# Writing out the loop over the middle slots, and transposing the state without its staging copy

### Which function is being tuned?

```python
for i in range(6):
    x = attn_layer(shift_tokens(x), Wqkv[i], q_scale[i], k_scale[i], Wo[i]) + x
    x = ffn_layer(shift_tokens(x), ln_g[i], ln_b[i], W1[i], b1[i], W2[i], b2[i]) + x

def attn_layer(x, ...):
    q, k, v = split(x @ Wqkv)          # 128 x 3072 per sequence
    q, k = rotate(l2norm(q) * qs), rotate(l2norm(k) * ksc)
    return local_attention(q, k, v) @ Wo
```

### Which lines change?

The loop over the middle slots becomes a loop of the program that builds the kernel, so all 16 slots of a layer are written out on every engine, and all addresses and counts are constants. The copy into `z_stage`, the tile and its semaphore go. TensorE's transpose reads `z` where it lies; where the copy had waited for the groups of the state to be ready, TensorE waits now, and only in front of the first of the sequences that such a wait covers.

```diff
@@ layer_slots
-            with eng_fori(0, (NB - 4) // 2) as pair:
+            for pair in range((NB - 4) // 2):
                 n = pair * 2 + 2
                 slot(T0 + n, n, 0)
                 slot(T0 + n + 1, n + 1, 1)
@@ TensorE
-            def x_transpose(T, behind=2):
-
-                pe.wait_ge(z_staged, T + 1)
+            def x_transpose(T, n, behind=2, groups=None):
+
+                if groups is not None:
+                    pe.wait_ge(z_ready, groups)
                 pe.wait_ge(tr_evac, T * 4 - behind)
-                pe.transpose(tr_ps[:, 0:128], z_stage[:], ident[:]).then_inc(zt_full, 1)
+                pe.transpose(tr_ps[:, 0:128], z[:, n, :] if isinstance(n, int) else tile_of(z, n), ident[:]).then_inc(zt_full, 1)
...
-                        x_transpose(T + 2)
+                        x_transpose(T + 2, n + 2)
...
-                x_transpose(T, behind=0)
+                x_transpose(T, 0, behind=0, groups=L * NF + (NB - NF + 1))
...
-                x_transpose(T + 1, behind=4)
+                x_transpose(T + 1, 1, behind=4)
@@ VectorE
-            def stage(T, n, groups_done):
-                dve.wait_ge(z_ready, groups_done)
-                dve.wait_ge(zt_full, T)
-                dve.tensor_scalar(z_stage[:], tile_of(z, n), 1.0, None, ALU.mult).then_inc(z_staged, 1)
...
-                    if front_on and not last_front:
-                        stage(T + 2, n + 2, L * 4 + 12)
-                    if front_on:
                         times_cos(T + 1, 2, L - 1)
...
-                stage(T, 0, L * NF + (NB - NF + 1))
...
-                stage(T + 1, 1, L * NF + (NB - NF + 1))
```

More of the change, by code:

```diff
@@ L90, in build @@
         w2 = sb("w2", [128, 3, D])
-        z_stage = sb("z_stage", [128, D])
         x_all = sb("x_all", [128, NT])
@@ L194, in build @@
         param_ready = sem("param_ready")
-        z_staged = sem("z_staged")
         x_split = sem("x_split")
@@ L647, in _ @@
             pe.wait_ge(xv_ready, NB)
-            x_transpose(NB, behind=0)
+            x_transpose(NB, 0, behind=0, groups=1)
             x_values(NB - 1, 1, 3)
@@ L654, in _ @@
                 first_chunk(NB, 1, m, proj_ps)
-            x_transpose(NB + 1, behind=4)
+            x_transpose(NB + 1, 1, behind=4, groups=2)
             qk_transpose(NB, 0, after_x=True)
@@ L1068, in _ @@
             dve.sem_inc(att_ready, 4 * NB)
-            dve.sem_inc(z_staged, NB)
             dve.memset(eps[:], LN_EPS)
@@ L1319, in _ @@
             z_out(0, 2)
-            stage(NB, 0, 1)
             x_add(NB - 2)
@@ L1331, in _ @@
             first_chunk(NB, 2, 0, proj_ps)
-            stage(NB + 1, 1, 2)
             first_chunk(NB, 3, 0, proj_ps)
```

### What did one profiled run look like?

The page is one execution under the profiler, slowest core; times in us unless marked ns, Lnnn a source line. Parts: engine busy times, 40 slices in busy tenths (PEclk is TensorE's granted clock), DMA queues, the critical chain, the costliest instruction groups (busy, mean ns, idle before and its releaser), DMA issues.

```text
span 1880.4 us, 85094 instructions
## 1 busy us (share of the span) xinstructions
PE 1735.8 (92%) x33584; PEld 1367.0 (73%) x33584; DVE 1622.8 (86%) x3868; ACT 1379.9 (73%) x3701; POOL 1329.8 (71%) x1226
## 2 busy tenths in 40 slices
PE   5999789999999998899998999998899998899997
PEld 3455467777777887787786778787787877777776
DVE  5788789999599998699996799996799995899995
ACT  3788668777677876678786677776677776677775
POOL 3555578788388887588885678884788883788882
PEclk9899899999999999999999999999999999999999
DMA  5000011111121111211111211110211110211111
GB/s 132 6 6 4 19 60 36 45 34 36 33 72 35 34 45 25 68 49 34 34 37 33 69 36 43 37 35 24 80 37 34 39 42 24 70 40 40 34 36 49
DMA packets 59088, 77.47 MB, mean 41 GB/s; under 512 B 16608, under 2 KB 31674, under 8 KB 57914
## 3 DMA queue, kind: packets, MB, share of 16 engines
q1 hardware_dynamic: 58938, 75.36, 15.2%
HBM read 22.63 MB, written 1.05 MB: 13 GB/s over the span
## 4 chain that ended last, share of the span: by engine, by line
PE 46%; DVE 28%; issue 13%; ACT 7%; POOL 5%; DVEq 1%; SPq 1%; DMA 0%; ACTq 0%; POOLq 0%
DVE by_sin L1088 8%; PE y_ps L524 8%; DVE by_cos L1088 7%; PE tr_ps L465 5%; PE proj_ps L455 5%; DVE sumsq L1100 5%; PE s_ps L476 5%; PE pv_ps L506 4%; PE s_ps L698 3%; ACT square L817 3%; PE proj_ps L457 3%; PE proj_ps L456 3%; POOL p_sb L1534 2%; PE proj_ps L684 2%; DVE z_stage L1294 1%
## 5 line engine op out<-in xcount | busy, mean ns | idle before, releaser
L1510 POOL TENSOR_TENSOR qk<-by_cos,by_sin 128x512 f32<-128x512 f32 x388 | 497.3, 1282 | 196.5 <-DVE by_sin L1088 196.4
L1517 POOL TENSOR_TENSOR qk<-qk,inv_norm 128x512 f32<-128x512 f32 x388 | 404.7, 1044 | 72.8 <-ACT inv_norm L823 59.6
L1088 DVE TENSOR_TENSOR by_cos<-proj_ps,tab 128x512 f32<-128x512 f32 x364 | 246.4, 677 | 43.2 <-ACT square L817 41.9
L455 PE MATMUL proj_ps<-w_hi,x_hi 128*128 128x512 f32 x546 | 261.0, 478 | 20.7 <-DVE by_sin L1088 18.3
L817 ACT ACTIVATE square<-proj_ps 128x512 f32<-128x512 f32 x364 | 216.8, 596 | 65.3 <-PE proj_ps L457 56.3
L1100 DVE TENSOR_REDUCE sumsq<-square 128x8 f32<-128x512 f32 x388 | 257.9, 665 | 0.0
L465 PE MATMUL tr_ps<-ident,qk 128*128 128x128 f32 x1544 | 239.8, 278 | 18.3 <-ACT x_hi L811 10.5
L1088 DVE TENSOR_TENSOR by_sin<-proj_ps,tab 128x512 f32<-128x512 f32 x364 | 247.0, 679 | 0.0
L1523 POOL TENSOR_TENSOR s_sb<-s_sb,row_max 128x512 f32<-128x512 f32 x192 | 207.2, 1079 | 42.5 <-DVE row_max L1119 41.0
L829 ACT ACTIVATE k_T<-tr_ps 128x512 f32<-128x512 f32 x193 | 115.4, 598 | 157.0 <-PE tr_ps L465 157.0
L465 PEld LDWEIGHTS tr_ps<-ident,qk 128*128 128x128 f32 x1544 | 177.5, 145 | 63.8 <-POOL qk L1517 46.6
(11 more groups left out here) (173 smaller groups left out, 4167.6 us busy)
## 6 DMA issues: line engine op xcount, KB each, us to landing
arena<-v SPq DMA_DIRECT2D x388, 130.0 KB
w_raw<-in_L_ffn_Wqkv SPq DMA_DIRECT2D x7, 1536.0 KB, 6.6
wo<-in_L_ffn_Wo SPq DMA_DIRECT2D x7, 512.0 KB, 4.0
w_raw<-in_L_ffn_W SPq DMA_DIRECT2D x7, 341.0 KB, 6.0
c_in<-in_ctx SPq DMA_DIRECT2D x16, 64.0 KB, 1.8
xn<-in_fside_BxS SPq DMA_DIRECT2D x1, 1024.0 KB, 6.7
out<-z SPq DMA_DIRECT2D x4, 256.0 KB, 3.1
w<-in_L_ffn_W SPq DMA_DIRECT2D x12, 64.0 KB
```

Source lines behind the costliest of these rows:

```text
L455: pe.matmul(ps[:], x_hi[:], w_hi[:, col], start=True, stop=False)
L1088: return dve.tensor_tensor(dst[:, c % 2, :].rearrange("p (h d) -> p h d", d=DH), ps, tb, ALU.mult)
L1510: pool.tensor_tensor(heads(qk[:, c, :]), heads(by_cos[:, c % 2, :]), heads(by_sin[:, c % 2, :])[:, :, ::-1, :], ALU.add).then_inc(qk_added, 1)
L1517: pool.tensor_tensor(ap, ap, inv_norm[:, c, :].unsqueeze(2).to_broadcast([128, 8, DH]), ALU.mult).then_inc(qk_ready, 1)
```

### How fast was the old version?

| | |
|---|---|
| median of 3 runs | 1879.1 us (1877.21 to 1880.45) |
| the profiled execution's own time | 1882.15 us |
| its span in the profile | 1880.4 us |
| granted TensorE clock, mean | 0.988 of full speed |
| PE (TensorE matmul) busy | 1735.8 us, 92% |
| PEld (TensorE weight load) busy | 1367.0 us, 73% |
| DVE (VectorE) busy | 1622.8 us, 86% |
| ACT (ScalarE) busy | 1379.9 us, 73% |
| POOL (GpSimd) busy | 1329.8 us, 71% |
| instructions fetched, two queues | 108 packets, 1.77 MB and 42 packets, 0.34 MB |

### What happened to the run time?

Faster: a run takes 0.7% less time than it did.

The changed kernel takes 1865.31 us (median of 4 runs, 1862.49 to 1866.28) against 1879.78 us before (4 runs, 1877.21 to 1882.34): a ratio of 0.993, 95% interval 0.9908 to 0.9952. It is faster, by 14.5 us; 26 us were forecast. The time lies within the range that was given, 1826 to 1885 us, and 12 us above the likeliest case of 1853 us.

What follows compares the result with a forecast made beforehand. The prediction took a ring through VectorE, TensorE and ScalarE, holding the copy, to bound the loop slots, then TensorE alone. It took 1879 less 33 gained, plus 8 for code stops, and predicted 1853 us, range 1826 to 1885.

Steps and rivals of the forecast that it cites:

- the ring that sets the slot: Loop slots, 72 of 96: time goes round VectorE, TensorE, ScalarE, VectorE; the z_stage copy holds 0.66 us of it.
- TensorE is full and sets the pace: Fifth projection in loop slots: some 0.35 us of the 0.59 us gap is a real stop; without it TensorE limits.
- The middle slots gain 0.35 to 0.45 us each: 72 loop slots: removing the copy's wait saves 0.35 to 0.45 us a slot, 25 to 32 us.
- the sum: Forecast total: 1879 less 33, plus 8 us, giving a predicted 1853 us.
- The written-out slots gain 3 to 5 us more: Slots already written out and the next layer's start lose a copy each here and there: an estimated 3 to 5 us.
- A stop of about 1 us in every third new slot: TensorE's new straight code in former loop slots: if stops come with dense straight code, some 20 us lost.
- half of that loss: Share of the some 20 us of TensorE code stops taken into the forecast, entered as plus 8 us.
- the 11 stops before, 10.5 us: TensorE stops within rows of scores, no semaphore holding it, up to 2.0 us; taken as lying in straight code.
- the stops belong to the loop's ends: Alternative for TensorE's existing stops in rows of scores: with the loop gone they vanish, giving up to 10 us.

### Why was the prediction right in direction and wrong in size?

The main cause of the outcome: the change makes the usual middle slot (slots 2 to 13, without a stop) 0.56 us shorter, 40.5 us over 72 slots, and gives 33.2 us of it back because TensorE, its loop written out, stops to wait for its own code. With the loop kept on TensorE alone and all else as changed the kernel took 1843.9 us against 1865.3 us, and the loss above the usual slot in the middle slots fell from 38.8 to 3.0 us.

- *VectorE's copy lies on the ring that sets the slot (VectorE's products, TensorE's fifth projection and what follows it, ScalarE's square, VectorE again), and with it gone TensorE is full and sets the pace.* Right. The chain of waits in a slot without a stop lies wholly on TensorE, and the wait for VectorE's sine product at the fifth projection, 18.3 us in 81 places before, is 3.9 us in 9.
- *The middle slots gain 0.35 to 0.45 us each, 25 to 32 us.* Right for the copy: with it taken away alone, loops kept, the slot went from 14.31 to 13.92 us, 0.39 us. For the whole change too small: the changed slot is 13.75 us. The further 0.17 us were not foreseen. They are TensorE's own: in the loop it issues about 0.1 us late ahead of a row of scores, some 0.14 us a slot. The chain of waits of the kernel before already held 0.09 us of this in every second slot, and the sum had no term for it.
- *The written-out slots gain 3 to 5 us more.* The profiled executions differ by 4.0 us there, and by 4.6 us ahead of the first layer, where the change does little. In the other four traces the first layer began between 232.8 and 236.6 us, after 234.6 us, before 239.2 us; a kernel that kept the copy had 232.8 us. What sets this was not tried.
- *A stop of about 1 us in every third new slot costs some 20 us, and half of that loss, 8 us net, is taken.* This is the step that failed. It was the right mechanism, and the 8 us taken were a quarter of its size. The stops are rarer than that, 16 of over 0.5 us in the 72 slots, but longer, and they cost 33.2 us net (38.8 us against 5.6 us before). Two terms were missing. First the length: TensorE goes on only 2.2 to 2.8 us behind the start of a fetch, and where values and scores lie side by side it has used up its code 0.4 to 0.9 us into that time, so stops of 1.5 to 2.1 us are the rule, 14 of the 16. Second the clock: in six of the slots the stop was followed by a granted clock of half for 3.4 us, and those slots take 16.9 to 17.4 us instead of 13.75. The length of 1 us came from a misreading: the 11 stops before, 10.5 us, were taken to lie in straight code. Four did, 6.0 us; two, 3.0 us, lay in a loop's first round, when the body is new; the other five, in later loop slots, were of 0.2 to 0.4 us and pulled the mean down. The six that came with new code were 1.0 to 1.95 us long. (In the sum, half of 20 us would be 10 and not 8, and 1879 less 33 plus 8 is 1854; neither matters beside the 25 us that were missing.)
- *If the stops belong to the loop's ends they vanish.* They do not: they are bound to new code. The kernel with loops on all engines and no copy had 3 stops of over 0.5 us in the middle slots, all in the first round, when the body is new.
- A term that no step had: the two halves of the change do not add up. Without the copy and with all loops kept, the kernel gained 30.6 us; written out with the copy kept, it took 1878.4 us, a ratio of 0.9999 to before; both together gained 14.5 us. Written out without the copy it lost 38.8 us to stops where it had lost 23.3 us with it, sixteen stops against ten. It was not that a wait on VectorE hid part of each stop, as a stop cost its slot its whole length there too (1.74 us of idle time, 1.73 us of slot); why there are more of them is open.
- That the time still fell inside the range owes something to luck: the stops cost 25 us more than was taken, and the usual slots gave some 12 us more than the middle of 25 to 32 us.

The Trainium skill, "Runtime: NRT & Kernel Launch", section "Instruction fetch mechanics", says that code comes in blocks of 16 KiB, 256 instructions, and that crossing into the next block is mostly hidden. The block size agrees: 263 packets of 4.31 MB are 16.4 KB each. Hidden it is here for most of the blocks, but not where TensorE uses some 256 instructions in 1.6 us: 14 of the 16 stops of over 0.5 us lie there.
The same section of the Trainium skill holds that a branch out of the fetched code costs a fetch, and that kernels prefer full unrolling for that. Here the measurement decides the other way: with TensorE's loop kept, queue 8 fetched nothing from the second of its six rounds to the last, and the loops kept on all engines, without the copy, ran at 1847.8 us against 1865.3 us written out.

What was shown by experiment is that the stops go with TensorE's new code and get shorter when a projection of large matmuls is put into the dense stretch of values and scores (idle times of mostly 1.5 to 2.1 us became 0.6 to 1.0 us, in a kernel that was slower, 1884.7 us, because the moved projection lengthened the ring). That a stop comes every fifth slot because five slots come to about 13 blocks, so that a block's end meets the dense stretch again, is worked out from the spacing of the fetches and was not tried.

### What carries over to other kernels?

The price of writing out this loop was set by the engine that issues most instructions in the least time. So count the instructions of its densest stretch and see in the trace how long a block takes from the start of its fetch to its use. When stops of the kernel before are to give the size of new ones, tell them apart first: a mean over long ones that come with new code and short ones that do not gave 1 us here, where the new stops were mostly of 1.5 to 2.1 us. A stop can cost twice, through TensorE's clock: in the slots where it fell, 1.7 to 2.0 us of idle time cost 3.2 to 3.7 us. Changes that come as a pair are worth timing apart: here taking the copy away was worth 30.6 us alone (with a fixed tile transposed in the state's place), writing out the loop nothing, and both together 14.5 us.

### What did the runs show of the hardware?

- A loop body of about 5 blocks of TensorE's code (two slots at 2.6 blocks, from 13 blocks in five slots) was fetched once and then ran five more rounds with no packet on queue 8, in all six layers of the kernel that kept the loop on TensorE alone.
- At the 20 stops of over 0.5 us in the changed kernel, a block was of use 2.2 to 2.8 us behind the start of its fetch, of which the packet itself took about 1.0 us (median).
- TensorE's granted clock fell to half within 0.9 us of the end of 6 of the 16 stops in the middle slots of the changed kernel, for 3.41 us each time by the clock's records (idle time before it 1.65 to 2.04 us, while ten other stops of 0.7 to 2.08 us brought no fall); the shorter stops in the middle slots of the kernel with the split stretch, up to 1.0 us of idle time, brought none down.
- In its loop TensorE issued 0.08 to 0.11 us late ahead of rows of scores, some 0.14 us a slot. Without the copy the usual slot was 13.92 us in the loop and 13.75 us written out.
